# Transformer block on one core: the routed experts computed for every token, or for the tokens routed to them

### What is the reference?

```python
def _L0_ffn_ref(x, router_w, wg_r, wu_r, wd_r, wg_s, wu_s, wd_s):
    flat = x.reshape(-1, 256)                                  # 4096 tokens
    gs = jnp.einsum('td,ndm->tnm', flat, wg_s)                 # 2 shared experts, m = 128
    us = jnp.einsum('td,ndm->tnm', flat, wu_s)
    out = jnp.einsum('tnm,nmd->td', jax.nn.silu(gs) * us, wd_s)
    probs = jax.nn.softmax((flat @ router_w).astype(jnp.float32), axis=-1)
    weights, indices = jax.lax.top_k(probs, 2)
    weights = weights / (weights.sum(axis=-1, keepdims=True) + 1e-09)
    comb = jnp.sum(jax.nn.one_hot(indices, 16) * weights[..., None], axis=1)
    g = jnp.einsum('td,edm->tem', flat, wg_r)                  # 16 routed experts, m = 64
    u = jnp.einsum('td,edm->tem', flat, wu_r)
    h = jax.nn.silu(g) * u * comb[:, :, None]
    return out + jnp.einsum('tem,emd->td', h, wd_r)
x = x + _layernorm(attention(_layernorm(x)))
x = x + _layernorm(_L0_ffn_ref(_layernorm(x)))
```

### What does the change do?

The shared experts and the router stay in blocks of 512, now unrolled; the routed experts get a path of their own, per batch of 2048 tokens. After the two best experts of a token are known, a matmul with a triangular matrix gives each token its rank among the tokens of its expert, and GpSimd scatters the token's normalised row twice, by indirect DMA, into per-expert regions of 2048 rows in DRAM, whose first 128 rows were filled with zeros (2 x 16 x 128 rows of 1 KB) at the start of the last head. `tables` works out on VectorE which expert each of 48 tiles of 128 rows belongs to and where its rows start. 24 pairs of tiles per batch then go through a software pipeline of slots: SyncE loads two tiles of rows, TensorE transposes them, multiplies by gates and ups of the tile's expert (addressed by a register), transposes the hidden rows and multiplies by the down weights; ScalarE copies the second tile's down weights, takes the Silu and copies the sums out; SyncE stores them to DRAM. Batch 0's slots lie among blocks 4 to 7, batch 1's after block 7. GpSimd gathers two result rows for each token, VectorE adds them with their weights to the shared sums, and normalisation and the final add follow. The 48 tiles are always computed, with the last ones of a batch empty where fewer are needed. Scattered rows are stored unweighted; the routing weight is applied after the gather.

```diff
                         wait(sp, "proj_ps", PREPS)
+                        wait(sp, "prep_sb", PREPS)
                         first_block["sync"](sp)
...
+    def place(dve, r):
+        bank = ps[:, bank_of(turn[(r, RK)])]
...
+                                          e_rows.unsqueeze(1).to_broadcast([P, CT, NE]), ALU.add))
+        dve.sem_inc(r_dv, 1)
+        link(dve, nc.vector.tensor_tensor(picked, picks[:, tiles_at(r)], ranks.unsqueeze(2).to_broadcast([P, CT, 2, NE]), ALU.mult))
+        link(dve, nc.vector.tensor_reduce(row_at[:, tiles_at(r)], picked, AX.X, ALU.add))
+        nc.vector.tensor_copy(put_at[:, tiles_at(r)], row_at[:, tiles_at(r)]).then_inc(put_sb, 1)
...
+    def tables(dve, b):
+
+        square = carve(scratch, 0, NE, NE)
+        link(dve, nc.vector.tensor_tensor(square, load_of.unsqueeze(2).to_broadcast([P, NE, NE]), k_rows.unsqueeze(1).to_broadcast([P, NE, NE]), ALU.is_gt))
+        link(dve, nc.vector.tensor_reduce(tiles_of, square, AX.X, ALU.add))
...
+    def fetch_rows(dve, b):
+
...
+        link(dve, nc.vector.tensor_reduce(over, wide_, AX.X, ALU.add))
+        link(dve, nc.vector.tensor_tensor(last, last, over, ALU.mult))
+        nc.vector.tensor_tensor(get_at[:, at], gap, last, ALU.add).then_inc(get_sb, 1)
...
     def sync_first(sp):
-        load(sp, 0)
+        load_attention(sp, 0)
+        load_x(sp, 0)
+        for b in range(B):
+            firsts = xs_dram[b].rearrange("(e s) d -> e s d", s=S)[:, 0:P, :]
+            sp.dma_start(firsts, io["c_zero"].unsqueeze(0).to_broadcast([NE, P, D])).then_inc(zero_in, 16)
         sp.dma_start(w_o, io["L0_attn_W_o"].rearrange("(k p) n -> p k n", p=P)).then_inc(c_in, 16)
...
+        sp.dma_start(route, io["c_route"]).then_inc(c_in, 16)
...
+    NP = NT // 2
+    PLACES = {4: ((), (), (), (), (-1, 0, 1, 2)), 5: ((3, 4), (5,), (6,), (7,), (8, 9)),
+              6: ((10, 11), (12,), (13,), (14,), (15, 16)), 7: ((17,), (18,), (19,), (20,), ())}
+    BEHIND = ((21, 22), (23, 24, 25))
+    slots_of = lambda r, place_: PLACES[r][place_] if r in PLACES else ()
+    SECOND = range(-1, NP + 2)
+
+    SUMS = {7: 0, 12: 1, 17: 2, 22: 3}
+    NORMS = {9: 0, 14: 1, 19: 2, 24: 3}
+    ADDS = {12: 0, 17: 1, 22: 2, 25: 3}
...
+                    return
+                g = pair_no(b, i)
+                if i == 0:
+                    sp.wait_ge(tab_sb, b + 1)
+                if i % 2 == 0:
+                    _, values = nc.values_load_multi_w_load_instructions(rows_tab[0:1, b, 2 * i:2 * i + 4], engines=[mybir.EngineType.SP],
+                                                                         min_val=0, max_val=ROWS_X - P)
+                    rows[0], rows[1] = values[0:2], values[2:4]
+                if i == 0:
+                    for par in range(2):
+                        sp.wait_ge(put_done[par], 128 * 2 * (b + 1))
+                need(sp, tr_ps, g - 2)
+                for a in range(2):
+                    sp.dma_start(xs[:, g % 3, a], xs_dram[b][bass.ds(rows[i % 2][a], P), :]).then_inc(xs_in[g % 3], 16)
+
+            def keep(b, i):
+                if not 0 <= i < NP:
+                    return
+                g = pair_no(b, i)
+                sp.wait_ge(y_done, g + 1)
+                sp.dma_start(y_dram[b][2 * i * P:2 * (i + 1) * P, :].rearrange("(a p) d -> p a d", p=P), y_sb[:, g % 2]).then_inc(y_out[g % 2], 16)
+
...
+            def scatter(r):
+                pool.wait_ge(zero_in, 16 * B)
+                pool.wait_ge(put_sb, r + 1)
+                pool.wait_ge(xn_sb, r + 1)
+                for j in range(CT):
+                    for i in range(2):
+                        at = put_at[:, r * CT + j, i:i + 1]
+                        nc.gpsimd.indirect_dma_start(xs_dram[r // 4], bass.IndirectOffsetOnAxis(ap=at, axis=0), xn[r % 2][:, j], None).then_inc(put_done[r % 2], 16)
+
+            def gather(n):
+                b = n // 4
+                if n % 4 == 0:
+                    pool.wait_ge(get_sb, b + 1)
+                    for par in range(2):
+                        pool.wait_ge(y_out[par], 16 * NP // 2 * (b + 1))
+                need(pool, sum_sb, n - 1)
+                for j in range(CT):
+                    for i in range(2):
+                        at = get_at[:, n * CT + j, i:i + 1]
+                        nc.gpsimd.indirect_dma_start(yg[n % 2][:, j, i], None, y_dram[b], bass.IndirectOffsetOnAxis(ap=at, axis=0)).then_inc(yg_in[n % 2], 16)
+
...
+            def slot(b, i):
+                if 0 <= i < NP:
+                    g = pair_no(b, i)
+                    act.wait_ge(gu_ps, g + 1)
+                    need(act, hr_sb, g - 1)
+                    gates = ps[:, GU, 0:2 * P].rearrange("p (a i m) -> p a i m", a=2, i=2)[:, :, 0]
+                    if i == 0:
+                        act.wait_ge(tab_sb, b + 1)
+                        act.wait_ge(dr_in, 16 * 2)
+                    if i % 2 == 0:
+                        _, values = nc.values_load_multi_w_load_instructions(exp_tab[0:1, b, 2 * i:2 * i + 4], engines=[mybir.EngineType.Activation],
+                                                                             min_val=0, max_val=(NE - 1) * 2 * MR)
+                        experts[i], experts[i + 1] = values[1], values[3]
+                    need(act, dn_ps, g - 1)
+                    nc.scalar.copy(w_b[MR:P, g % 2], w_dr[MR:P, bass.ds(experts[i] * 2, D)]).then_inc(wb_sb, 1)
+                    nc.scalar.activation(gate_r[:, g % 2], gates, ACT.Silu).then_inc(gate_sb, 1)
+                if 0 <= i - 2 < NP:
+                    g = pair_no(b, i - 2)
+                    act.wait_ge(dn_ps, g + 1)
+                    need(act, y_out[g % 2], 16 * (g // 2))
+                    nc.scalar.copy(y_sb[:, g % 2], ps[:, DOWN[0]:DOWN[1] + 1, 0:D]).then_inc(y_done, 1)
...
+            def turn_rows(b, i):
+                if not 0 <= i < NP:
+                    return
+                g = pair_no(b, i)
...
+                for k in range(KD):
+                    for a in range(2):
+                        at = (2 * k + a) * P
+                        m = nc.tensor.transpose(ps[:, TR, at:at + P], xs[:, g % 3, a, k * P:(k + 1) * P], ident[:, :])
+                m.then_inc(tr_ps, 1)
+
...
+                need(pe, hr_sb, g)
+                for a in range(2):
+                    at = a * P
                     for k in range(KD):
-                        m = nc.tensor.matmul(ps[:, G + h % 2], w_up[:, 0, k, h], x(k), start=k == 0, stop=k == KD - 1)
-                    m.then_inc(g_ps, 1)
-                    wait(pe, "hu_sb", n * HT + (h - 1 if h >= 2 else 0))
-                    if h == NSH:
-                        wait(pe, "r_cp", (n + 1) * USES)
-                    if h > NSH:
-                        wait(pe, "h_sb", n * NR + h - NSH)
+                        m = nc.tensor.matmul(ps[:, GU, at:at + P], xsT[:, g % 2, k, a], w_gu[:, k * NE * P:(k + 1) * NE * P][:, bass.ds(experts[i][a], P)],
+                                             start=k == 0, stop=k == KD - 1)
+                m.then_inc(gu_ps, 1)
+
+            def turn_hidden(b, i):
+                if not 0 <= i < NP:
+                    return
+                g = pair_no(b, i)
+                pe.wait_ge(hr_sb, g + 1)
+                need(pe, hT_sb, g)
+                nc.tensor.transpose(ps[:, HT_, 0:P], hid_r[:, g % 2].rearrange("p a m -> p (a m)"), ident[:, :]).then_inc(hT_ps, 1)
+
+            def downs(b, i):
+                if not 0 <= i < NP:
+                    return
+                g = pair_no(b, i)
+                pe.wait_ge(hT_sb, g + 1)
+                pe.wait_ge(wb_sb, g + 1)
+                need(pe, y_done, g)
+                nc.tensor.matmul(ps[:, DOWN[0], 0:D], hT[0:MR, g % 2], w_dr[0:MR, bass.ds(experts[i][0] * 2, D)], start=True, stop=True)
+                nc.tensor.matmul(ps[:, DOWN[1], 0:D], hT[MR:P, g % 2], w_b[MR:P, g % 2], start=True, stop=True).then_inc(dn_ps, 1)
+
+            def slot(b, i):
+                if i == -1:
+                    pe.wait_ge(tab_sb, b + 1)
+                    pe.wait_ge(gu_in, 16 * 4)
+                    pe.wait_ge(dr_in, 16 * 2)
+                turn_rows(b, i + 1)
+                gates_and_ups(b, i)
+                turn_hidden(b, i - 1)
+                downs(b, i - 2)
...
+            def slot(b, i):
+                if 0 <= i + 1 < NP:
+                    g = pair_no(b, i + 1)
+                    dve.wait_ge(tr_ps, g + 1)
+                    need(dve, gu_ps, g - 1)
+                    nc.vector.tensor_copy(xsT[:, g % 2].rearrange("p k a t -> p (k a t)"), ps[:, TR]).then_inc(tr_sb, 1)
+                if 0 <= i - 1 < NP:
+                    g = pair_no(b, i - 1)
+                    dve.wait_ge(hT_ps, g + 1)
+                    need(dve, dn_ps, g - 1)
+                    nc.vector.tensor_copy(hT[:, g % 2], ps[:, HT_, 0:P]).then_inc(hT_sb, 1)
+                if 0 <= i < NP:
+                    g = pair_no(b, i)
```

(325 more changed lines are left out.)

493 lines of the change are left out of this document (262 added, 231 removed).

### Where does the old version spend its time?

How to read it: one execution, slowest core, us unless ns; L and a number is a source line. 1 busy time by engine, 2 the same in 40 slices (tenths; PEclk the granted TensorE clock), 3 DMA queues, 4 the chain that set the end, 5 groups by cost and what they waited for, 6 DMA issues and landing times. The chain is left out here.

```text
span 1643.1 us, 26430 instructions
## 1 busy us (share of the span) xinstructions
PE 1553.8 (95%) x8752; PEld 685.6 (42%) x8753; DVE 558.6 (34%) x1624; ACT 1121.3 (68%) x1330; POOL 58.6 (4%) x104
## 2 busy tenths in 40 slices
PE   7769999999999999999999999987999999999996
PEld 5523333333333333333333333333646556556554
DVE  5612323313323323223222122132453543444442
ACT  4459999999999999999999999982222223223210
POOL 1000000000000000000000000000000000000000
PEclk9879999999999999999999999997999999999998
DMA  7565664575466466456556446522010010001000
GB/s 190 206 145 130 165 129 128 134 157 130 118 156 147 109 147 161 112 129 161 107 134 143 95 104 132 119 51 78 27 39 13 26 38 13 26 15 37 1 13 15
DMA packets 105425, 163.42 MB, mean 99 GB/s; under 512 B 52080, under 2 KB 72304, under 8 KB 96928
## 3 DMA queue, kind: packets, MB, share of 16 engines
q1 hardware_dynamic: 105376, 162.83, 41.1%
HBM read 120.84 MB, written 41.94 MB: 99 GB/s over the span
## 5 line engine op out<-in xcount | busy, mean ns | idle before, releaser
L702 ACT ACTIVATE work<-ps 128x1024 f32<-128x1024 f32 x1024 | 951.3, 1084 | 68.9 <-DVE ps L536 36.4
L632 PE MATMUL ps<-work 128*32 128x512 f32 x4096 | 548.1, 607 | 0.0
L624 PE MATMUL ps<-Q_st,K_st 64*128 64x512 f32 (+3 forms) x2432 | 440.9, 430 | 43.0 <-ACT work L702 28.2
L624 PEld LDWEIGHTS ps<-Q_st,K_st 64*128 64x128 f32 x2432 | 230.9, 184 | 541.5 <-ACT work L702 450.5
L536 DVE TENSOR_TENSOR ps<-ps,small 128x128 f32<-128x128 f32 x512 | 153.5, 300 | 743.0 <-PE ps L624 741.4
L1816 PE MATMUL ps<-xT,stack 128*128 (+1 forms) x320 | 156.7, 612 | 1.5 <-PEq L455 1.5
L1824 PE MATMUL ps<-xT,stack 128*128 (+1 forms) x320 | 151.3, 595 | 0.0
L1839 PE MATMUL ps<-stack,work 128*128 128x256 f32 x640 | 141.3, 380 | 0.0
L1789 ACT ACTIVATE work<-ps 128x512 f32<-128x512 f32 x80 | 47.6, 595 | 135.4 <-PE ps L1816 135.3
L632 PEld LDWEIGHTS ps<-work 128*32 128x32 f32 x4096 | 80.9, 108 | 113.7 <-issue 87.7
L1839 PEld LDWEIGHTS ps<-stack,work 128*128 128x128 f32 x640 | 120.4, 190 | 16.0 <-issue 0.2
(11 more groups left out here) (115 smaller groups left out, 746.7 us busy)
## 6 DMA issues: line engine op xcount, KB each, us to landing
K_st<-halves_dram SPq DMA_DIRECT2D x256, 256.0 KB, 5.6
halves_dram<-work SPq DMA_DIRECT2D x64, 512.0 KB, 3.7
Q_st<-halves_dram SPq DMA_DIRECT2D x256, 128.0 KB, 5.6
work<-in_L_attn_x SPq DMA_DIRECT2D x16, 512.0 KB, 4.9
attn_dram<-work SPq DMA_DIRECT2D x16, 256.0 KB, 6.6
work<-attn_dram SPq DMA_DIRECT2D x8, 512.0 KB, 3.9
out<-work SPq DMA_DIRECT2D x8, 512.0 KB, 2.9
decay<-in_c_decay SPq DMA_DIRECT2D x8, 256.0 KB, 10.4
```

The lines of the kernel that those rows point to most:

```text
L624: m = nc.tensor.matmul(ps[:, half_of(s, half) + c % 2, q0 % CH:q0 % CH + w], K_st[tile, par, a, s * P:(s + 1) * P], Q_st[tile, par, a, at: ...
L632: m = nc.tensor.matmul(ps[STRIP * c:STRIP * (c + 1), ACC + par], Vg[:, par, s], probs[:, probs_of(par, s), chunk(c)], start=s == 0, stop=s ...
L702: nc.scalar.activation(probs[:, probs_of(par, s), half * HALF:(half + 1) * HALF], src, ACT.Exp, scale=SCALE).then_inc(s_["exp_done"], 1)
```

### What were the times without the change?

| what | value |
|---|---|
| time, median of 3 runs | 1644.38 us (1644.21 to 1645.72) |
| the profiled execution's own time | 1644.78 us |
| its span | 1643.1 us, 26430 instructions |
| PE busy | 1553.8 us (95%) x8752 |
| weight loads (PEld) busy | 685.6 us (42%) |
| DVE busy | 558.6 us (34%) |
| ACT busy | 1121.3 us (68%) |
| POOL busy | 58.6 us (4%) x104 |
| DMA | 163.42 MB, mean 99 GB/s |

### What happened to the run time?

The edit saved 3.7% of the run time.

The changed kernel takes 1584.07 us, median of 4 (1582.35 to 1585.9), against 1644.42 us: 60 us less, a ratio of 0.9632 with a 95% interval of 0.9615 to 0.9648. The forecast was 1575 (1515 to 1640) and faster. The profiled execution has a span of 1579.6 us.

The account below looks back on a forecast made before the run. The prediction took TensorE to bound the kernel from 1127 us on. From 1644 us it took off 215 for less TensorE work and added 157 of waiting, 1586, then took 1575 us, range 1515 to 1640.

Parts of the forecast that it names:

- 301 us of TensorE work: Routed stage: 152 us for eight blocks of 19 us plus 149 us for 48 pairs, if TensorE alone set the time.
- 157 us of waiting: Routed stage: waiting added back for pairs (+67), blocks 0 to 3 (+20), tables and scatter (+20), end (+40), zero fill (+10).
- gain of 215 us: Routed stage: its 516 us of the span would fall to 301 us if TensorE alone set the time.
- Pairs, 4.5 us each: 48 pairs: Silu and multiply chain, register loads and SyncE's three DMAs stretch each from 3.1 to 4.5 us (+67).
- eight gate-and-up passes: Each pair on TensorE: eight passes bound by weight loads of 0.19 us, 1.5 us of the pair's 3.1 us.
- Blocks without pairs: Blocks 0 to 3: no pairs there to hide the router's chain, +20 us.
- Tables and scatter between the batches: Between batch 0 and batch 1: tables and scatter add 20 us of waiting.
- The end, 40 us: Kernel end: store, gather, add and norm for four blocks, replacing the short end of one block, +40 us.
- The zero fill: Zero fill of the scatter regions, ahead of the constants: +10 us.
- pair and end may come out shorter: Last step: pairs and end may be shorter than estimated, so 1575 us is taken instead of the sum of 1586.
- the 640 down passes: Routed stage before the change: 640 down passes run without idle time before them, a sign that TensorE bounds it.
- The way to end slower: Pairs of 6 us (+72 us) and 2 us of GpSimd per indirect DMA (last 32 gathers +25): about 1675 us; slower 0.12.

### Why was the prediction right, and which of its terms were not?

**The main cause.** The time fell because the routed experts' share of TensorE's work fell, from about 365 us (8 blocks of 45.6 us: eight hidden tiles of 3.95 us and eight tenths of a 17.5 us down product) to 127 us for 48 pairs. From the kernel before, the stage as one window (start and end, length, then busy us (count) of PE, PEld, DVE, ACT, POOL, then clock, DMA share and GB/s), and the gates of two routed tiles in a row, 3.95 us apart:

```profile
1127.47:1643.10 515.63, 500.89 (x1708) 290.55 (x1708) 217.97 (x677) 126.06 (x207) 23.57 (x29) 0.98 0.07 23
...
1153.24 1.98 PE L1816 MATMUL ps<-xT,stack 128*128 x4
...
1157.19 1.99 PE L1816 MATMUL ps<-xT,stack 128*128 x4
```

In the stage TensorE's busy time fell from 501 to 278 us, by 223; what is left beside the routed experts is 151 us, where 501 less 365 had been 136, with the rank matmuls added. The change kept only 60 of that, because the stage is no longer bound by TensorE. With the pairs left out altogether the kernel took 1451 us, so that they add 133 us to the 1584; and the same run shows 325 us of stage for those 151 us of TensorE work (278 less 151 are the 127 of the pairs). So of the 365 us that the dense experts took, 60 were won, about 133 went to the pairs, and the other 172, by this estimate, to what carries rows to them and back and to the chains between the engines (the 325 us less 151 of TensorE work give 174). How much of the 172 is scatter, tables, gathers or norms is not shown one by one.

**Term by term.** The forecast had 301 us of TensorE work and 157 us of waiting, 458 us in all, which made 1586 us, and took 1575 from it. Measured were 278 us of TensorE work and 177 us of waiting, 455 us in all: the total was right because 23 us too much work and 20 us too little waiting cancel. (The forecast's gain of 215 us, 516 less 301, looks near the measured 223, but of the 516 us TensorE worked only 501: work against work, the forecast is 200.) The parts:

- Pairs, 4.5 us each (216 us): batch 1's took 107.6 us for 24, that is 4.5; batch 0's, among the blocks, about 3.5 (156.5 us less 57 for three blocks at the forecast's 19 and 14.8 for the stall below, by 24; a split by estimate, as no run separates blocks and pairs there). In all about 192, so 24 less than forecast. Nearly all of that is TensorE's work, which was mis-sized: 2.65 us a pair (127 by 48) and not 3.1. The forecast had eight gate-and-up passes bound by weight loads of 0.19 us each, 1.5 us; at full clock the eight loads take 0.97 us together and the passes 1.15 us. The waiting in a pair was right in size (192 less 127, by 48: 1.4 us, as forecast), but what holds a pair was named only roughly (the Silu and multiply, register loads, three DMAs). One part is an order: ScalarE's copy of down weights stood ahead of the Silu and waited for down products that TensorE issues after the gates. With the Silu moved ahead of that copy the kernel took 1567.4 us, 17 less, and the gates' wait for the multiply in batch 1 fell from 20.4 to 6.4 us. Register loads on ScalarE, in every second pair, are another: with the Silu moved ahead it starts 1.3 us after the gates where there are loads and 0.04 us after them where there are none. No run shows what the kernel would take without the loads.
- Blocks without pairs, 20 us: right in size. Five blocks, not four, came before the first pair, in 117 us, against 95 at 19 us each: 22 more.
- Tables and scatter between the batches, 20 us: 20.5, in another place. VectorE works out batch 1's tables while batch 0 still has pairs to do, and TensorE stands for 14.8 us of it; 5.7 more pass before batch 1's first transposes, which wait for their rows (5.83 us by their row). The scatter holds neither: its last DMA is issued by 1380.1 us, and SyncE asks for batch 1's first rows only at 1400.5, behind the stores of batch 0's last sums. From the timeline of the changed kernel (the last down products ahead of the stall, tables, the copy that ends it, the transposes):

```profile
1369.35 0.38 PE L2176 MATMUL ps<-small,work 64*128 64x256 f32 x1
...
1370.95 0.90 DVE L1768 TENSOR_TENSOR decay<-decay 1x720 f32<-1x720 f32 x1
...
1382.66 0.69 DVE L1804 TENSOR_REDUCE xT<-decay 128x32 f32<-128x512 f32 x1
...
1383.72 0.68 DVE L2237 COPY work<-ps 128x512 f32<-128x512 f32 x1
...
1384.55 1.09 PE L2140 MATMUL ps<-ident,work 128*128 128x128 f32 x4 [14.82 <-DVE work L2237]
```

- The end, 40 us: mis-sized, the largest miss. It takes 68.3 us. GpSimd issues 32 gathers one after the other, one every 1.25 us, which alone is 40 us, and the operations of the norms queue between them; store, first landing and the last block's sum, norm and add come on top. With half of these gathers left out the end took 54.1 us and the kernel 1571 us.
- The zero fill, 10 us: nothing to be seen, at most 1.4. Its two DMAs took 17.6 us to land, behind the last head; the head's last TensorE operation began at 1119.49 us, against 1118.13 before.

So the sum of 1586 met the profiled span of 1580 by errors that cancel (pairs -24, end +28, fill -10, and a few us elsewhere), and that 1575 lies within 9 us of the measured 1584 is in part luck. The steps that failed are the end at 40 us, which is the issue of its gathers alone, and with it the last step, "pair and end may come out shorter": the pair did, the end did not. One reading was of the wrong row: for the 640 down passes the forecast gives the row of their weight loads, with 16.0 us idle; the page has 0.0 us for the passes themselves, so that the conclusion, TensorE full before the change, stands.

**The way to end slower** that was named, pairs of 6 us and 2 us of GpSimd for each gather, did not come: the runs had 4.0 and 1.25 us.

Part of a pair's price is not settled: batch 1's pairs share VectorE with batch 0's sums and norms (a pair with sums in it took 6.7 us from gates to gates, 1457.71 to 1464.39, and the gates after it ran at half the clock, 2.07 us instead of 1.15). No run separated the two.

### What carries over to other kernels?

When work is made sparse on an engine that was full, price what is left by its chain, not by its busy time: leave the sparse products out in thought and ask how long scatter, tables, gather and norms take alone. Here they filled, with shared experts and router, 325 us of a stage in which TensorE had 151 us of work, and the products added only 2.8 us a pair. In a software pipeline, look for the operation that is first in an engine's order but waits for the oldest stage; taken out of the loop by a change of order, it gave 17 us. And do not read one pair for all: here the row of ScalarE's copy named down products as what ended its wait, but in the pair with register loads the loads ended 0.75 us after them.

### What did the runs show of the hardware?

An indirect DMA of 128 rows of 1 KB mostly occupies GpSimd for 0.95 us (mean 0.99), and the next begins 0.30 us after it, whether it scatters or gathers, and also where nothing holds it back. From the end of the changed kernel (start us, duration us):

```profile
1519.62 0.95 POOL L1995 DMA_INDIRECT xT<-y_dram,decay  x1 [0.30 <-issue]
1520.87 0.95 POOL L1995 DMA_INDIRECT xT<-y_dram,decay  x1 [0.30 <-issue]
```

A gather lands in 2.9 us (median from issue). The Trainium skill ("DMA: Bandwidth & Descriptors", section "Anatomy of one DMA — SWDGE (gpsimd) path") gives 2.0 us plus the bytes by 436 GB/s for a DMA of GpSimd's, 2.3 us for 128 KB by its figures, an estimate; the trace is somewhat above. The same section says that one can "emit a lot of descriptors before the incremental cost shows up": here each DMA had 128 rows, so no run shows what a row adds; the issue of one took 1.25 us, and 32 of them set the end of the kernel.

In the parts where TensorE waits its granted clock falls (0.86 over batch 1's stretch; 1.00 in the windows from 1404 to 1526 us before). Windows on two sets of eight gate-and-up passes, one in a full run of pairs, one after the pair in which VectorE's sums held TensorE up, 3.0 us without a matmul (columns as in the windows above):

```profile
1453.70:1454.80 1.10, 1.10 (x9) 0.99 (x9) 0.32 (x1) 0.00 (x0) 0.80 (x2) 1.00 0.61 133
1464.40:1466.40 2.00, 2.00 (x9) 1.88 (x9) 0.06 (x1) 0.00 (x0) 0.00 (x0) 0.50 0.00 0
```

At the granted clock of 1.00 (2.4 GHz) the eight passes take 1.15 us, at 0.50 (1.2 GHz) 2.07.
